# A mixture of experts behind a graph layer: two result banks by tile and last-layer weights split an expert ahead

## The chip, the core and the metric

The kernel runs on one core of one Trainium2 chip. The metric is the device time of one execution in microseconds (us). The engines are called TensorE (PE in the rows), VectorE (DVE), ScalarE (ACT), GpSimd (POOL) and SyncE (SP). Each takes its instructions in the order in which the program lists them and waits on semaphores, counters that other engines or finished transfers raise.

## The reference

A graph of 6250 nodes with 256 features and 100000 edges passes through two layers; each adds the result of a graph attention and then of a mixture of experts to the features. The change lies in the first mixture (six experts with three weight matrices of 256 x 256, the two best experts for each node):

```python
def _L0_ffn_ref(features, router_w1, router_b1, router_w2, router_b2, expert_w1, expert_b1, expert_w2, expert_b2, expert_w3, expert_b3):
    rh = jax.nn.relu(features @ router_w1 + router_b1)
    expert_logits = jax.nn.softmax(rh @ router_w2 + router_b2, axis=-1)
    top_w, top_i = jax.lax.top_k(expert_logits, TOP_K)
    routing_weights = jax.nn.softmax(top_w, axis=-1)
    h1 = jax.nn.relu(jnp.einsum('bsd,edh->bseh', features, expert_w1) + expert_b1)
    h2 = jax.nn.relu(jnp.einsum('bseh,ehf->bsef', h1, expert_w2) + expert_b2)
    expert_out = jnp.einsum('bsef,efo->bseo', h2, expert_w3) + expert_b3
    sel = jnp.take_along_axis(expert_out, top_i[:, :, :, None], axis=2)
    return jnp.sum(sel * routing_weights[..., None], axis=2)
...
x = x + _L0_gnn_ref(_layernorm(x, axis=-1), edge_index, ...)
x = x + _L0_ffn_ref(_layernorm(x, axis=-1)[None], ...)[0]
x = x + _L1_gnn_ref(_layernorm(x, axis=-1), edge_index, ...)
x = x + _L1_ffn_ref(_layernorm(x, axis=-1)[None], ...)[0]
```

## The kernel before

The program is a row of stages, each a block that all engines enter and leave together: `setup`, `project` with tags a0 and a1, `experts` with tag e0, `project` b0, `attention`, `project` b1, `experts` with tag e1. `experts` is written once for both mixtures; the argument `deep` is true for the first (tag e0, three matrices an expert) and false for the second.

The stage before has written each node's row to the places of its two experts in DRAM, so that the rows of an expert stand together and are cut into tiles of 256 rows (`MT`), two blocks of 128 (`SUB`). A tile has one expert. Its number, its first row and whether it begins a new expert are read from a table in memory (`field`, line 1151; `expert`, `begins`). In this execution the first stage has 52 tiles and five changes of expert, which are called switches here.

All products are taken in three parts: each operand is held as a rounded high part and a low part, and `product` (line 1291) multiplies high by high, high by low and low by high. So every set of weights is split into high and low before it is used, and so is every activation.

Each engine runs its own list over the tiles, by hand shifted against the others:

- TensorE (`trip`, line 1343): in the trip of tile r it does the first layer of tile r+2 (`first`), the transposes of tile r+4 (`turn`), the second layer of tile r+1 (`middle`) and the last layer of tile r (`final`, line 1330). `final` waits until the second activations are ready, until VectorE has copied the results of tile r-1 out (`o_ready`), and, by expert, until the last-layer weights are split (`wl_split`). Its products go to two PSUM banks, `pO[0]` for the first 128 rows and `pO[1]` for the others, the same two for every tile.
- ScalarE makes the high parts of the activations, of the transposed rows and of the first and second weights.
- VectorE (`trip`, line 1506) makes the low parts: of the rows of tile r+3 (`x_out`, writes `e_xT_low`), of the first activations of tile r+2, of the second activations of tile r+1, between them copies the row indices of tile r+4 out of the row buffer (`shares`), and ends the trip with `o_out(r)` (line 1489): wait until a result buffer is free (`ob_free`), copy the indices (`e_to`, line 1493), wait for `tile_done`, add the bias and write the result to `e_ob` (line 1498), which raises `o_ready`.
- SyncE loads the rows of a tile (`e_xs`, line 1277, 257 KB) as soon as `shares` has freed the buffer.
- GpSimd (`trip`, line 1230) waits for `tile_done` of tile t. Where tile t+1 begins an expert, it splits that expert's last-layer weights (`split_last`: a copy, line 1220, and a subtraction, line 1222) into the one pair of buffers `WL`, and starts the loads of the next expert's last and middle weights. Then it waits until the scatters of tile t-1 have landed (`landed`), raises `ob_free` (lines 1249 and 1252), and, when `o_ready` allows, writes tile t's two halves of 128 rows to DRAM by two indirect transfers, the scatters (line 1196), which send rows to the places that `e_to` lists.

Semaphores start above zero (`lift`), so that the first waits pass; `freed(eng, sem, n)` waits for n + 1.

Of the kernel before, what the change touches and what calls it, by code (L numbers as in the profile page):

```python
# [12 lines left out]
P = 128  # L13
# [54 lines left out]
def freed(eng, sem, n):  # L68

    eng.wait_ge(sem, n + 1)  # L70
# [1014 lines left out]
def experts(K, tag, E, H, func, deep):  # L1085
# [8 lines left out]
    D = 2 if deep else 1  # L1094
    RING = 2 if deep else 4
    NP = 1 if deep else 2
    W = K.weights[tag]
    with ExitStack() as stack:
# [6 lines left out]
        WM = parts("WM", [P, HC, H]) if deep else None  # L1105
        WL = parts("WL", [P, HC, DIM])
        rawA, rawM, rawL = W.raw["a"], W.raw.get("m"), W.raw["l"]
# [13 lines left out]
        pH = [pb(f"pH{n}", [P, 512]) for n in range(4)]  # L1121
        pO = [pb(f"pO{n}", [P, 512]) for n in range(2)]

# [47 lines left out]
        def blocks(w, p):  # L1171

            n = HC // NP
            return w[:, p * n:(p + 1) * n, :]

        with nc.Block() as block:
            @block.gpsimd
            def _(gp):
# [8 lines left out]
                def scatter(t, b):  # L1187

                    for s in range(SUB):
                        freed(gp, o_ready, t * SUB + (s + 1))  # L1190
                        if not deep and s > 0:
                            gp.wait_ge(sent[s - 1], t * 16 + 16)
                        gp.sem_inc(passed, 1)
                        at = bass.IndirectOffsetOnAxis(ap=to[b][:, s:s + 1], axis=0)
                        if deep:
                            gp.indirect_dma_start(K.YS, at, ob[b][:, s, :], None).then_inc(sent[s], 16)  # L1196
                        else:
                            gp.indirect_dma_start(K.out, at, ob[b][:, s, :], None, bounds_check=NODES - 1, oob_is_err=False,  # L1198
                                                  compute_op=ALU.add).then_inc(sent[s], 16)
# [15 lines left out]
                def split_last(e):  # L1215

                    gp.wait_ge(W.loaded["l"], e * 16 + 16)
                    gp.sem_inc(passed, 1)
                    for p in range(NP):
                        nc.gpsimd.tensor_copy(blocks(WL[0], p), blocks(rawL, p)).then_inc(wl_high, 1)  # L1220
                        gp.wait_ge(wl_high, e * NP + (p + 1))
                        nc.gpsimd.tensor_tensor(blocks(WL[1], p), blocks(rawL, p), blocks(WL[0], p), ALU.subtract).then_inc(wl_split, 1)  # L1222

# [6 lines left out]
                def trip(i, b):  # L1230
# [4 lines left out]
                    with begins(gp, t + 1):  # L1235
                        e = expert(gp, t + 1)
                        split_last(e)
                        next_last(e)
                        if deep:
                            next_middle(e)  # L1240
                        else:
                            next_first(e)
                    if deep:
# [12 lines left out]
                for w, done, n in (("a", wa_split, NP), ("l", wl_split, NP), ("m", wm_split, 1)):  # L1256
                    if w != "m" or deep:
                        gp.wait_ge(done, n + 1)
                        W.load(gp, w, 1)
                if deep:  # L1260
                    with begins(gp, 1):
                        next_first(expert(gp, 1))
# [27 lines left out]
            def _(pe):  # L1290
# [39 lines left out]
                def final(t, b):  # L1330
                    e = expert(pe, t)
                    act_in = (mT if deep else hT)[b]
                    unit_done(pe, ml_ready if deep else fl_ready, t * HC + (HC - 1))
                    freed(pe, o_ready if deep else scaled_ready, t * SUB)
                    for k in range(HC):
                        if k % (HC // NP) == 0:
                            freed(pe, wl_split, e * NP + (k // (HC // NP) + 1))
                        for s in range(SUB):
                            last = product(pO[s][:, 0:DIM], [a[:, k, s * P:(s + 1) * P] for a in act_in],
                                           [w[:, k, :] for w in WL], k == 0, k == HC - 1)  # L1340
                    last.then_inc(tile_done, 1)
# [27 lines left out]
            def _(act):  # L1369
# [29 lines left out]

                def scale(t):  # L1400

# [4 lines left out]
                    for s in range(SUB):  # L1406
                        nc.scalar.activation(scaled[:, s, :], pO[s][:, 0:DIM], ACT.Copy,
                                             scale=share[:, at, s:s + 1].rearrange("p o s -> p (o s)")).then_inc(scaled_ready, 1)

                def trip(i, b, begin, between, end):  # L1410
# [19 lines left out]
                    if end and not deep:  # L1430
                        scale(r)

# [19 lines left out]
            def _(v):  # L1452
# [36 lines left out]
                def o_out(t, b):  # L1489
# [6 lines left out]
                    for s in range(SUB):  # L1496
                        if deep:
                            V.tensor_tensor(ob[b][:, s, :], pO[s][:, 0:DIM], W.bias["l"][:, bass.ds(e, 1), :].rearrange("p o d -> p (o d)"),  # L1498
                                            ALU.add).then_inc(o_ready, 1)
                            continue  # L1500
# [22 lines left out]

                lift(v, (wa_split, wm_split, xT_ready, share_ready, to_ready, o_ready))
                v.sem_inc(fl_ready, RING)
# [345 lines left out]
```

## Time and profile before

| what | us |
|---|---|
| three timed runs | 2794.5, 2798.22, 2798.76; median 2798.22 |
| profiled execution, its own time | 2794.99 |
| span of that execution in the trace | 2793.4 |
| TensorE busy | 2048.5 (73%) |
| VectorE busy | 1540.9 (55%) |
| ScalarE busy | 998.2 (36%) |
| GpSimd busy | 1478.4 (53%) |

The span is the time that the trace covers; the execution's own time is 1.6 us longer. Times in the rows below count from the span's start. The first expert stage fills about 420 to 737 us. In a row of the timeline the bracket at the end tells how long the engine sat idle before the instruction and what ended that; "issue" means that nothing the profile shows was waited for. Buffer numbers are left out of names, so `e_pO` is either bank. The name `e_` stands for either expert stage; times and the operand `e_mT`, which only the first has, tell them apart. A transfer's time to landing runs from its issue to the semaphore of the last part.

### The profile page before, as it was taken

The page shows a single profiled execution, that of the slowest core. Times are in us where ns is not written, and L with a number is a line of the kernel's source. Part 1 is how long each engine was busy: PE and PEld are TensorE (multiplying, and loading weights), DVE is VectorE, ACT ScalarE, POOL GpSimd, SP SyncE. Part 2 cuts the span into 40 slices and gives each one's busy share as a digit, 9 for nine tenths or more (in the row PEclk, how much of TensorE's full clock was granted, in tenths as well). Part 3 has the DMA queues.
Part 4 walks back from the last instruction along what each step waited for, and adds up shares of the span by engine and source line. Part 5 has one row for each costly group of instructions (what it writes and reads, how often), then busy time and mean ns, then how long its engine had stood idle before and what let it go on. Part 6 is the DMA issues. An engine that isn't in the chain of part 4 may idle for free. (4 is left out here: it accounts for less than half of the span.)

```text
span 2793.4 us, 55782 instructions
## 1 busy us (share of the span) xinstructions
PE 2048.5 (73%) x13130; PEld 1841.3 (66%) x13131; DVE 1540.9 (55%) x4163; ACT 998.2 (36%) x2712; POOL 1478.4 (53%) x1463
## 2 busy tenths in 40 slices
PE   2623317989475887877888788886636999999997
PEld 1422217988354666666666666664526999999997
DVE  5456535555483556555555555565644554565544
ACT  1333316766241111111111111111524666565664
POOL 1157753434204777777777777775572343334323
PEclk9855558999796888888888888888557999999999
DMA  6312233333353444444444444444452243333331
GB/s 156 108 43 76 76 104 110 108 98 106 121 185 85 113 112 114 114 112 113 115 112 113 113 113 112 112 114 105 142 179 79 38 101 47 72 66 71 70 49 21
DMA packets 232421, 279.34 MB, mean 100 GB/s; under 512 B 103017, under 2 KB 186580, under 8 KB 232140
## 3 DMA queue, kind: packets, MB, share of 16 engines
q0 software_dynamic: 82384, 201.42, 27.5%
q1 hardware_dynamic: 149222, 76.64, 10.8%
q10 hardware_dynamic: 776, 0.89, 0.1%
q14 instruction: 30, 0.25, 0.0%
q8 instruction: 9, 0.15, 0.0%
HBM read 202.11 MB, written 78.46 MB: 100 GB/s over the span
## 5 line engine op out<-in xcount | busy, mean ns | idle before, releaser
L1675 POOL DMA_INDIRECT at_G<-h_as,at_idx x850 | 806.5, 949 | 269.5 <-issue 266.5
L1826 PE MATMUL at_pAgg<-at_G,at_OH 128*128 128x260 f32 x1700 | 540.9, 484 | 160.2 <-DVE at_ACC L1724 94.5
L1826 PEld LDWEIGHTS at_pAgg<-at_G,at_OH 128*128 128x128 f32 x1700 | 403.9, 245 | 261.4 <-DVE at_G L1706 181.4
L1198 POOL DMA_INDIRECT out_dram<-e_ob,e_to x108 | 171.5, 1588 | 401.1 <-DMA out_dram<-e_ob,e_to 190.9
L1390 ACT ACTIVATE e_full<-e_pH,g_bias_hidden 128x256 f32<-128x256 f32 x640 | 321.5, 502 | 108.4 <-PE e_pH L1295 89.3
L1784 ACT ACTIVATE at_OT<-at_pTr 128x384 f32<-128x384 f32 (+1 forms) x300 | 125.7, 470 | 655.8 <-PE at_pTr L1811 655.5
L1706 DVE TENSOR_TENSOR at_G<-at_G,at_pIds 128x1536 f32<-128x1536 f32 x150 | 249.9, 1666 | 153.0 <-ACT at_pIds L1791 153.0
L1471 DVE TENSOR_TENSOR e_hT_low<-e_full,e_hT_high 128x256 fp32r<-128x256 f32 x536 | 258.3, 495 | 108.2 <-ACT e_hT_high L1391 107.4
L1293 PE MATMUL e_pH<-e_xT_high,e_WA_high 128*128 128x256 f32 x1072 | 309.3, 289 | 6.8 <-DVE e_WA_low L1466 4.6
L1295 PE MATMUL e_pH<-e_xT_high,e_WA_low 128*128 128x256 f32 x1072 | 303.5, 283 | 0.0
L1294 PE MATMUL e_pH<-e_xT_low,e_WA_high 128*128 128x256 f32 x1072 | 303.5, 283 | 0.0
L1391 ACT ACTIVATE e_hT_high<-e_pH,g_bias_hidden 128x256 fp32r<-128x256 f32 x536 | 274.3, 512 | 0.0
L1293 PE MATMUL e_pO<-e_WL_high,e_hT_high 128*128 128x256 f32 x864 | 249.8, 289 | 5.8 <-POOL e_WL_low L1222 4.2
L1295 PE MATMUL e_pO<-e_WL_high,e_hT_low 128*128 128x256 f32 x864 | 244.1, 282 | 0.0
L1294 PE MATMUL e_pO<-e_WL_low,e_hT_high 128*128 128x256 f32 x864 | 243.2, 282 | 0.0
L1819 PEld LDWEIGHTS at_pAd<-at_cur,at_OT 128*128 128x128 f32 x1700 | 207.3, 200 | 43.6 <-ACT at_OT L1784 43.6
L1819 PE MATMUL at_pAd<-at_cur,at_OT 128*128 128x8 f32 x1700 | 211.1, 261 | 31.8 <-ACT at_OT L1784 31.8
L1293 PEld LDWEIGHTS e_pH<-e_xT_high,e_WA_high 128*128 128x128 f32 x1072 | 204.8, 191 | 11.3 <-issue 8.4
L1294 PEld LDWEIGHTS e_pH<-e_xT_low,e_WA_high 128*128 128x128 f32 x1072 | 205.0, 191 | 0.0
L1295 PEld LDWEIGHTS e_pH<-e_xT_high,e_WA_low 128*128 128x128 f32 x1072 | 204.5, 191 | 0.0
L1196 POOL DMA_INDIRECT expert_out<-e_ob,e_to x104 | 103.6, 996 | 168.8 <-DVE e_ob L1498 89.2
L1293 PEld LDWEIGHTS e_pO<-e_WL_high,e_hT_high 128*128 128x128 f32 x864 | 162.6, 188 | 10.3 <-POOL e_WL_low L1222 6.3
(311 smaller groups left out, 3843.4 us busy)
## 6 DMA issues: line engine op xcount, KB each, us to landing
e_xs<-slot_rows_e SPq DMA_DIRECT2D x55, 261.0 KB
e_xs<-slot_rows_e SPq DMA_DIRECT2D x54, 257.0 KB
at_G<-h_as,at_idx POOLq DMA_INDIRECT x850
b_rows<-expert_out SPq DMA_DIRECT2D x14, 896.0 KB, 7.3
g_raw_first<-in_L_ffn_W_dram POOLq DMA_DIRECT2D x8, 1024.0 KB, 8.3
g_raw_last<-in_L_ffn_W_dram POOLq DMA_DIRECT2D x8, 1024.0 KB, 6.3
xt_ar<-a_og SPq DMA_DIRECT2D x7, 910.0 KB, 4.3
h_as<-b_og SPq DMA_DIRECT2D x7, 910.0 KB
```

The costliest lines, as they stand in the source:

```text
L1198: gp.indirect_dma_start(K.out, at, ob[b][:, s, :], None, bounds_check=NODES - 1, oob_is_err=False, compute_op=ALU.add).then_inc(sent[s], 16)
L1293: nc.tensor.matmul(out, left[0], right[0], start=start, stop=False)
L1294: nc.tensor.matmul(out, left[0], right[1], start=False, stop=False)
L1295: return nc.tensor.matmul(out, left[1], right[0], start=False, stop=stop)
L1390: nc.scalar.activation(full[n][:, :], pH[n][:, 0:MT], func, bias=at)
L1391: nc.scalar.activation(to[b][0][:, u, :], pH[n][:, 0:MT], func, bias=at).then_inc(h_done, 1)
L1471: V.tensor_tensor(to[b][1][:, u, :], full[base + u % RING][:, :], to[b][0][:, u, :], ALU.subtract).then_inc(l_done, 1)
L1675: gp.indirect_dma_start(G[j][:, c, :], None, K.T1, bass.IndirectOffsetOnAxis(ap=idx[j][:, c:c + 1], axis=0)).then_inc(gathered[j], 16)
L1706: V.tensor_tensor(rows, rows, ex, ALU.mult).then_inc(msg_ready, 1)
L1784: nc.scalar.activation(OT[j][:, a:z, :].rearrange("n c p -> n (c p)"), pTr[h][:, 0:(z - a) * P], ACT.Copy).then_inc(ot_ready, 1)
L1819: last = nc.tensor.matmul(pAd[j][:, 8 * c:8 * c + 8], OT[j][:, c, :], cur[:, :], start=True, stop=True)
L1826: last = nc.tensor.matmul(pAgg[:, 0:DIM + 4], OH[j][:, c, :], G[j][:, c, :], start=(j == 0 and c == 0), stop=(j == NJ - 1 and c == CHUNKS[ ...
```

## The change

In the stage with tag e0 three things change; the other expert stage keeps its instructions.

- The results of even tiles go to bank `pO[0]` and of odd tiles to `pO[1]`, the two blocks of 128 rows side by side in one bank. The order of `final` turns: all products of the first block, then all of the second. `o_ready` starts two higher, so that `final(r)` waits for the copies of tile r-2 instead of r-1; GpSimd's wait on `o_ready` is raised by the same two.
- `WL` holds two experts, in halves by the expert's number. TensorE takes the half by an address from a register.
- GpSimd splits, at the switch to expert e, the last-layer weights of expert e+1, and then loads those of e+2. The weights of expert 1 are split, and those of expert 2 loaded, ahead of the loop.

```diff
--- before.py
+++ after.py
@@ -1093,6 +1093,7 @@
     RING = 2 if deep else 4
+    AHEAD = SUB if deep else 0
@@ -1103,7 +1104,8 @@
-        WL = parts("WL", [P, HC, DIM])
+        NL = 2 if deep else 1
+        WL = parts("WL", [P, NL * HC, DIM])
@@ -1119,7 +1121,11 @@
-        pO = [pb(f"pO{n}", [P, 512]) for n in range(2)]
+        pO = [pb(f"pO{n}", [P, SUB, DIM]) for n in range(2)]
+
+        def result(b, s):
+
+            return pO[b][:, s, :] if deep else pO[s][:, 0, :]
@@ -1173,6 +1179,13 @@
+        def half(w, e):
+
+            if not deep:
+                return w
+            at = slice(e % 2 * HC, (e % 2 + 1) * HC) if isinstance(e, int) else bass.ds((e % 2) * HC, HC)
+            return w[:, at, :]
@@ -1187,7 +1200,7 @@
-                        freed(gp, o_ready, t * SUB + (s + 1))
+                        freed(gp, o_ready, t * SUB + (s + 1 + AHEAD))
@@ -1217,9 +1230,10 @@
                     for p in range(NP):
-                        nc.gpsimd.tensor_copy(blocks(WL[0], p), blocks(rawL, p)).then_inc(wl_high, 1)
+                        high, low = (blocks(half(w, e), p) for w in WL)
+                        nc.gpsimd.tensor_copy(high, blocks(rawL, p)).then_inc(wl_high, 1)
                         gp.wait_ge(wl_high, e * NP + (p + 1))
-                        nc.gpsimd.tensor_tensor(blocks(WL[1], p), blocks(rawL, p), blocks(WL[0], p), ALU.subtract).then_inc(wl_split, 1)
+                        nc.gpsimd.tensor_tensor(low, blocks(rawL, p), high, ALU.subtract).then_inc(wl_split, 1)
@@ -1234,11 +1248,14 @@
                         e = expert(gp, t + 1)
-                        split_last(e)
-                        next_last(e)
                         if deep:
+                            with gp.If(e < E - 1):
+                                split_last(gp.snap(e + 1))
+                                next_last(gp.snap(e + 1))
                             next_middle(e)
                         else:
+                            split_last(e)
+                            next_last(e)
                             next_first(e)
@@ -1258,6 +1275,10 @@
+                if deep:
+                    split_last(1)
+                    gp.wait_ge(wl_split, 3)
+                    W.load(gp, "l", 2)
                 if deep:
                     with begins(gp, 1):
                         next_first(expert(gp, 1))
@@ -1330,14 +1351,15 @@
+                    at = [pe.snap((e % 2) * HC + k) for k in range(HC)] if deep else None
                     unit_done(pe, ml_ready if deep else fl_ready, t * HC + (HC - 1))
                     freed(pe, o_ready if deep else scaled_ready, t * SUB)
-                    for k in range(HC):
-                        if k % (HC // NP) == 0:
+                    for n in range(HC * SUB):
+                        k, s = (n % HC, n // HC) if deep else (n // SUB, n % SUB)
+                        if s == 0 and k % (HC // NP) == 0:
                             freed(pe, wl_split, e * NP + (k // (HC // NP) + 1))
-                        for s in range(SUB):
-                            last = product(pO[s][:, 0:DIM], [a[:, k, s * P:(s + 1) * P] for a in act_in],
-                                           [w[:, k, :] for w in WL], k == 0, k == HC - 1)
+                        right = [w[:, bass.ds(at[k], 1), :].rearrange("p o d -> p (o d)") if deep else w[:, k, :] for w in WL]
+                        last = product(result(b, s), [a[:, k, s * P:(s + 1) * P] for a in act_in], right, k == 0, k == HC - 1)
@@ -1495,7 +1517,7 @@
-                            V.tensor_tensor(ob[b][:, s, :], pO[s][:, 0:DIM], W.bias["l"][:, bass.ds(e, 1), :].rearrange("p o d -> p (o d)"),
+                            V.tensor_tensor(ob[b][:, s, :], result(b, s), W.bias["l"][:, bass.ds(e, 1), :].rearrange("p o d -> p (o d)"),
                                             ALU.add).then_inc(o_ready, 1)
@@ -1521,7 +1543,7 @@
-                lift(v, (wa_split, wm_split, xT_ready, share_ready, to_ready, o_ready))
+                lift(v, (wa_split, wm_split, xT_ready, share_ready, to_ready) + (o_ready,) * (1 + AHEAD))
...
```

`blocks` and `parts` are unchanged; the lines left out hand `b` through to ScalarE's `scale`, which only the other stage calls.

TensorE, `final` of an even tile in the loop, before: `e0_pO0` and `e0_pO1` are the banks, `phase0_22` is `o_ready`, `phase0_5` is `wl_split`.

```order
L70 REGISTER_ALU [waits phase0_22]
L1293 MATMUL e0_pO0<-e0_WL_high,e0_mT0_high 128x256 [waits phase0_5]
L1294 MATMUL e0_pO0<-e0_WL_low,e0_mT0_high 128x256
L1295 MATMUL e0_pO0<-e0_WL_high,e0_mT0_low 128x256
L1293 MATMUL e0_pO1<-e0_WL_high,e0_mT0_high 128x256
L1294 MATMUL e0_pO1<-e0_WL_low,e0_mT0_high 128x256
L1295 MATMUL e0_pO1<-e0_WL_high,e0_mT0_low 128x256
```

The same place after the change:

```order
L70 REGISTER_ALU [waits phase0_22]
L1314 ISA [waits phase0_5]
L1314 MATMUL e0_pO0<-e0_WL_high,e0_mT0_high 128x256
L1315 REGISTER_ALU
L1315 MATMUL e0_pO0<-e0_WL_low,e0_mT0_high 128x256
L1316 MATMUL e0_pO0<-e0_WL_high,e0_mT0_low 128x256
L1314 ISA
L1314 MATMUL e0_pO0<-e0_WL_high,e0_mT0_high 128x256
L1315 REGISTER_ALU
L1315 MATMUL e0_pO0<-e0_WL_low,e0_mT0_high 128x256
L1316 MATMUL e0_pO0<-e0_WL_high,e0_mT0_low 128x256
L1314 MATMUL e0_pO0<-e0_WL_high,e0_mT0_high 128x256
```

The two blocks no longer take turns in two banks: six products in a row write the first block, six the second, and every one of an even tile writes `e0_pO0`. Four register steps have come between the products of the first block.

GpSimd in the loop, at a switch, before: the split of the expert that begins, then the load of the next one's last weights (`phase0_4` is `wl_high`, `g_e0_loaded_l` the load's semaphore).

```order
L1217 ISA
L1220 CAST e0_WL_high<-g_raw_last 128x512 [waits g_e0_loaded_l]
L1221 REGISTER_ALU
L1222 TENSOR_TENSOR e0_WL_low<-g_raw_last,e0_WL_high 128x512 [waits phase0_4]
L70 REGISTER_ALU
L1227 COMPARE_AND_BRANCH [waits phase0_5]
L1069 ISA
L1069 DMA g_raw_last<-in_L0_ffn_expert_w3_dram 128x2x256
```

After the change:

```order
L1252 COMPARE_AND_BRANCH
L1230 ISA
L1234 ISA [waits g_e0_loaded_l]
L1234 COPY e0_WL_high<-g_raw_last 128x512
L1235 REGISTER_ALU
L1236 REGISTER_ALU [waits phase0_4]
L1236 TENSOR_TENSOR e0_WL_low<-g_raw_last,e0_WL_high 128x512
L70 REGISTER_ALU
L1241 COMPARE_AND_BRANCH [waits phase0_5]
L1069 ISA
L1069 DMA g_raw_last<-in_L0_ffn_expert_w3_dram 128x2x256
```

The split stands in the same place behind one more branch and works on the expert after; five rows have to do with its address and that branch.

GpSimd ahead of the loop, before: the split of expert 0 and the loads for expert 1.

```order
L1220 CAST e0_WL_high<-g_raw_last 128x512 [waits g_e0_loaded_l]
L1222 TENSOR_TENSOR e0_WL_low<-g_raw_last,e0_WL_high 128x512 [waits phase0_4]
L1069 DMA g_raw_first<-in_L0_ffn_expert_w1_dram 128x2x256 [waits phase0_1]
L1069 DMA g_raw_last<-in_L0_ffn_expert_w3_dram 128x2x256 [waits phase0_5]
L1069 DMA g_raw_first<-in_L0_ffn_expert_w2_dram 128x2x256 [waits phase0_3]
```

After the change:

```order
L1234 CAST e0_WL_high<-g_raw_last 128x512 [waits g_e0_loaded_l]
L1236 TENSOR_TENSOR e0_WL_low<-g_raw_last,e0_WL_high 128x512 [waits phase0_4]
L1069 DMA g_raw_first<-in_L0_ffn_expert_w1_dram 128x2x256 [waits phase0_1]
L1069 DMA g_raw_last<-in_L0_ffn_expert_w3_dram 128x2x256 [waits phase0_5]
L1069 DMA g_raw_first<-in_L0_ffn_expert_w2_dram 128x2x256 [waits phase0_3]
L1234 CAST e0_WL_high<-g_raw_last 128x512 [waits g_e0_loaded_l]
L1236 TENSOR_TENSOR e0_WL_low<-g_raw_last,e0_WL_high 128x512 [waits phase0_4]
L1069 DMA g_raw_last<-in_L0_ffn_expert_w3_dram 128x2x256 [waits phase0_5]
```

One split, with a wait for the load just started, and one load have been added in front of the loop.

## Rows read from the trace of the kernel before

**Rows 1.** The page's first line.
```profile
span 2793.4 us, 55782 instructions
```

**Rows 2.** Instructions that write `e_pO`, 437 to 735 us: duration ns min/median/max, first, last.
```profile
L1293 PE MATMUL e_pO<-e_WL_high,e_mT_high x208: 277/281/583, 437.3 to 721.9; 128*128 128x256 f32 x104
```

**Rows 3.** Waits of TensorE, 437 to 735 us: total us, times, longest.
```profile
PE e_pO L1293 <- DVE e_ob L1498: 12.9, 18, 1.4
PE e_pO L1293 <- POOL e_WL_low L1222: 11.4, 5, 4.9
```

**Rows 4.** Windows of the scatters alone: us, POOL busy (count), granted clock, DMA, GB/s.
```profile
460.23:484.26 24.03, 7.87 (x9) 1.00 0.37 99
492.07:555.94 63.87, 26.51 (x26) 0.99 0.34 106
555.94:564.33 8.39, 2.18 (x3) 1.00 0.52 151
564.33:642.25 77.92, 25.46 (x26) 1.00 0.32 92
642.25:650.06 7.81, 1.98 (x2) 0.78 0.44 135
650.06:698.93 48.87, 19.97 (x20) 1.00 0.34 106
698.93:706.11 7.18, 1.92 (x3) 1.00 0.32 93
706.11:729.70 23.59, 9.71 (x11) 0.90 0.17 61
```

**Rows 5.** Line 1196's scatters: 492.07 to 545, then 564.33 to 642.25 us.
```profile
DMA to landing us min/median/max: 2.4/2.4/2.5
DMA to landing us min/median/max: 3.6/3.7/3.8
```

**Rows 6.** Timeline, slow pace: start, us, engine, operation [idle before, releaser].
```profile
605.61 0.17 DVE L1493 COPY e_to<-e_to_all 128x2 int32 x1 [3.10 <-POOLq L1249]
606.39 0.97 POOL L1196 DMA_INDIRECT expert_out<-e_ob,e_to  x1 [3.78 <-DVE e_ob L1498]
607.67 0.97 POOL L1196 DMA_INDIRECT expert_out<-e_ob,e_to  x1 [0.30 <-issue]
608.04 0.38 SPq L1277 DMA_DIRECT2D e_xs<-slot_rows_e  x1
611.61 0.17 DVE L1493 COPY e_to<-e_to_all 128x2 int32 x1 [3.02 <-POOLq L1252]
```

**Rows 7.** Timeline, fast pace.
```profile
505.98 0.38 SPq L1277 DMA_DIRECT2D e_xs<-slot_rows_e  x1
506.33 0.97 POOL L1196 DMA_INDIRECT expert_out<-e_ob,e_to  x1 [2.47 <-issue]
508.07 0.17 DVE L1493 COPY e_to<-e_to_all 128x2 int32 x1 [1.29 <-issue]
```

**Rows 8.** Timeline around three switches of expert: TensorE, VectorE, POOL, SyncE's queue.
```profile
488.55 0.58 PE L1293 MATMUL e_pO<-e_WL_high,e_mT_high 128*128 128x256 f32 x1 [4.89 <-POOL e_WL_low L1222]
491.26 0.17 DVE L1493 COPY e_to<-e_to_all 128x2 int32 x1 [4.82 <-POOLq L1252]
492.07 1.04 POOL L1196 DMA_INDIRECT expert_out<-e_ob,e_to  x1 [1.21 <-DVE e_ob L1498]
495.24 0.38 SPq L1277 DMA_DIRECT2D e_xs<-slot_rows_e  x1
560.82 0.38 PE L1293 MATMUL e_pO<-e_WL_high,e_mT_high 128*128 128x256 f32 x1 [0.50 <-POOL e_WL_low L1222]
646.56 0.58 PE L1293 MATMUL e_pO<-e_WL_high,e_mT_high 128*128 128x256 f32 x1 [4.85 <-POOL e_WL_low L1222]
```

**Rows 9.** Line 1149, 564.33 to 642.25 us: a register step of TensorE's queue, ns.
```profile
L1149 PEldq FUSED_REGOPS  x13: 42/47/47, 566.3 to 638.0; - x13
```

**Rows 10.** Timeline, POOL's first scatter of the stage.
```profile
444.27 1.05 POOL L1196 DMA_INDIRECT expert_out<-e_ob,e_to  x1 [19.07 <-DVE e_ob L1498]
```

More of the change, by code:

```diff
@@ L1398, in x_highs, with scale @@
                     nc.scalar.activation(xT[b][0][:, :, :], pX[b][:, :, :], ACT.Copy).then_inc(x_high, 1)
-                def scale(t):
+                def scale(t, b):
                     at = slice(t, t + 1) if isinstance(t, int) else bass.ds(t, 1)
@@ L1406, in scale @@
                     for s in range(SUB):
-                        nc.scalar.activation(scaled[:, s, :], pO[s][:, 0:DIM], ACT.Copy,
+                        nc.scalar.activation(scaled[:, s, :], result(b, s), ACT.Copy,
                                              scale=share[:, at, s:s + 1].rearrange("p o s -> p (o s)")).then_inc(scaled_ready, 1)
@@ L1430, in trip @@
                     if end and not deep:
-                        scale(r)
+                        scale(r, b)
                 act.sem_inc(fh_ready, RING)
```

## The prediction

> **What bounds the kernel now.** I read the page first, for the span [rows 1], then the views of the first expert stage, the only part of the program that the diff changes. In its instruction list the last result matmul starts at 721.9 us [rows 2]; the last scatter pair of GpSimd (POOL) starts at 729.70 us, the end of the last window of [rows 4]. The stage, 52 tiles long, is ended by the scatters, not by TensorE.
>
> The table of waits names the two stalls that the edits aim at: TensorE waits 12.9 us in 18 cases for the result copy `e_ob` and 11.4 us in 5 cases for the last-layer split `e_WL_low` [rows 3]. The question is what stands behind them. Between its split trips, POOL does per tile two scatters, waits until both have landed, frees a result buffer (`ob_free`) and goes on. The windows over the scatter instructions alone, cut at starts of a tile's first scatter, show two paces of this loop: 4 tiles in 24.03 us (6.01 us a tile), 13 tiles in 63.87 us (26 scatters, 4.91), 13 tiles in 77.92 us (5.99), 10 tiles in 48.87 us (4.89), and 5 without row loads at the end in 23.59 us (4.72) [rows 4]. The scatters' time to landing, median, is 2.4 us in the fast stretch up to 545 us and 3.7 us in the slow window from 564.33 us [rows 5]. The difference, 1.3 us, is the larger part of 5.99 - 4.91.
>
> The timeline shows why. In the slow stretch VectorE's `e_to` waits 3.1 us for POOL's release (605.61), starts the moment it comes, and the row load `e_xs`, which SyncE issues when VectorE has copied out the indices, follows 2.43 us later (608.04). POOL's first scatter, released by the same event, starts at 606.39; so the load is issued 1.65 us into the pair, with the second scatter (607.67), and the second scatter lands late; the next release comes late by the same amount, and the next tile repeats it (`e_to` at 611.61, after a wait of 3.0 us) [rows 6]. In the fast stretch VectorE comes later than the release (`e_to` at 508.07 waits 1.29 us for nothing but its own instruction stream), and the load (505.98) goes out 0.35 us ahead of the first scatter (506.33) and is out of the way [rows 7]. So the slow pace is a loop of POOL, VectorE and the row load that feeds itself whenever VectorE arrives before POOL; TensorE is not in it. Its `e_ob` waits are an effect: the `e_ob` that it waits for is itself late.
>
> The Trainium skill, DMA: Bandwidth & Descriptors, section "Issuing engines are not separate DMA queues", says that transfers started by different engines run on the same DMA engines and interleave. The 2.4 against 3.7 us agree with it, and by it no edit on TensorE would shorten the slow pace.
>
> What ended the slow pace in this run? The first result matmul after each split waited 4.89 us (488.55), 0.50 us (560.82) and 4.85 us (646.56) in the three middle switches [rows 8]. After the long waits came the fast windows (492.07 and 650.06), after the short one the slow window (564.33) [rows 4]. The long stall of TensorE made VectorE late again: at the first one the release came at 491.26, but the row load went out only at 495.24, 3.17 us after the scatter at 492.07 [rows 8], behind the pair.
>
> **The change, part by part.** *Split one expert ahead.* POOL's work at a switch keeps its place and length; it only works on the following expert. The waits on `e_WL_low` go, 11.4 us on TensorE. What is late next: TensorE runs final of the new expert's first tile at once, VectorE is at its `e_to` before the release at 491.26, as before, but now the result is there, so its run of instructions is the one of [rows 6]: load at 491.26 + 2.43 = 493.69 us, which is 1.62 us after the scatter at 492.07. That is the slow offset (1.65), not the one that led to the fast window (3.17). So the slow pace starts at 492.07 and nothing later in the stage breaks it: every later switch is without its stall as well, and TensorE, at under 4.91 us a tile, always stays ahead of 5.99.
>
> Priced by windows, from the scatter at 492.07 to the last pair at 729.70:
> - 13 intervals 492.07 to 555.94: 13 x 5.99 = 77.9 for 63.9, +14.0 us.
> - switch interval 555.94 to 564.33: 7.81 (the switch at 642.25, which came out of the slow pace) for 8.39, -0.6 us.
> - 13 intervals to 642.25: as they are, 0; the switch 642.25 to 650.06: 7.81, 0.
> - 10 intervals 650.06 to 698.93: 59.9 for 48.9, +11.0 us.
> - 698.93 to 706.11: no expert is left to split ahead, so a plain slow interval, 5.99 for 7.18, -1.2 us.
> - last 5 intervals, row loads over: 0.
>
> Sum +23.2 us. The tiles before 492.07 keep their times: from the second on, the pace there is POOL's.
>
> *Result banks.* TensorE may run final of a tile while the previous result is still being copied. That saves part of the 12.9 us on TensorE [rows 3], worth nothing on the path while POOL is slower: the next tile's first layer needs VectorE's `e_xT_low`, which stands in VectorE's stream behind the same `e_ob`. So 0; the cover is the POOL loop, and without it the edit would give at most those 12.9 us.
>
> *Addresses from registers.* The order gives four register steps more among a tile's 12 result products and two address computations ahead. The nearest row is a register step of TensorE's queue, 47 ns [rows 9]: 6 x 0.047 = 0.3 us a tile if none overlaps. TensorE has 5.99 - 4.91 = 1.1 us to spare a tile, so 0; uncovered, 52 x 0.3 = 15 us; below nothing is excluded since nothing is taken away. On POOL some five such steps at four switches: at most 1 us; I take 0.
>
> *Start.* One split and one load more stand before the loop, and the split waits for its load to land; queued behind it are the loop's first trip and a load of first-layer weights, which nobody needs yet. POOL waited there 19.07 us for the first result (444.27) [rows 10]; 0, bounded by -1 and +2 us for a load beside the first row loads.
>
> The profiled execution took 2794.99 us (span 2793.4 us): 2794.99 + 23.2 = 2818.2 us. The median of the runs before, 2798.22, lies 3.2 us above it, and by it the sum would be 2821.4. I take 2820 us, between them.
>
> **The rivals**, each from 2820 - 23.2 = 2796.8 us.
> *A, TensorE is the bound, faster.* If the slow pace is made by TensorE's late start of final, both edits end it everywhere: the slow window's 13 intervals come down to 4.91 (-14.0 us), the switch at 555.94 to 7.81 (-0.6), the last switch to 4.72 (-2.5), and the 4 intervals from 460.23 to 4.91 (-4.4): 2775 us. It decides from the point where VectorE reaches `e_to` after POOL's release, not before. For it: the waits of [rows 3]. Against it: in the slow pace `e_to` waits for POOL's release, not for TensorE [rows 6], and the scatters land 1.3 us later there [rows 5]. The Trainium skill, Perfetto Trace Analysis, section "Optimizing Tensor Performance", advises to rotate matmul groups through PSUM banks so that one group's evacuation overlaps the next group's matmuls; that is this rival. In the fast windows the trace leaves it next to nothing: POOL's loop alone takes 4.72 us even where no row loads are left [rows 4].
> *B, locked only in part.* At one switch something else of VectorE's (its share of the weight splits) is late enough to set the fast offset again, and one of the two fast windows stays: 2820 - 11.0 or - 14.0, 2809 or 2806 us. For it: offsets of -0.35 and 3.17 us are fast and 1.65 slow, so some 2 us decide.
> *C, it comes out even.* The paces only change places: slow where it was fast, fast from 564.33 to 642.25: +14.0 + 11.0 - 14.0 - 1.8 at the switches, 2806 us; with the stretch ahead of 492.07 fast as well, 2802 us.
> *D, the register steps count.* In the fast pace TensorE has no slack; if A held, 15 us would come back: 2790 us.
>
> **How the numbers follow.** Slow pace locked to the end 0.66 (own range 2813 to 2828: the sum by either base, 2818.2 or 2821.4, with 5.9 to 6.08 us in each of the 24 intervals that turn slow, 2 us each way, and 3 to 4 us for the start's bounds and for the runs before, which lie 2794.5 to 2798.76 us); B and the slower half of C 0.11; even 0.07; A 0.12, D 0.04. A measurement of this kernel can tell about 0.2% (5.6 us) from no change. Faster 0.16, same 0.07, slower 0.77. The range that leaves out no more than 2 in 10 reaches from 2797 to 2832 us: the locked case, B and C; A and D lie under it.
>
> **What would show it.** Right: no wait of TensorE on `e_WL_low`; `e_to` waits about 3 us for POOL in nearly every tile from the second expert on; scatter pairs 5.99 us apart through to the last five; the second scatter landing in 3.7 us throughout; TensorE's waits moved from the result products to the first-layer products, behind `e_xT_low`; last pair near 753 us. Wrong: pairs 4.9 us apart after 492 us, or `e_to` without a wait there, means that VectorE's burst is not the compact one I assume, and then A or B holds; a result matmul group that takes longer than the same group before means D.

## The result, and the profile after

The changed kernel takes 2822.03 us (median of 7 runs, 2817.99 to 2825.47), the kernel before 2796.76 us (8 runs, 2794.5 to 2798.76): a ratio of 1.0091 with a 95% interval of 1.0079 to 1.0102, so 25 us slower. The forecast was 2820 us. The profiled execution of the changed kernel took 2823.99 us; the first line of its page answers [rows 1]:

```profile
span 2822.0 us, 56003 instructions
```

The span grew by 28.6 us. The windows over the scatters alone (line 1209 now), cut at the same scatter pairs as [rows 4] except that the ten intervals from 664.64 us stand in two pieces, have the columns us, POOL busy (count), granted clock, DMA share, GB/s:

```profile
461.45:485.31 23.86, 7.79 (x8) 1.00 0.34 101
493.29:571.22 77.93, 25.33 (x26) 0.96 0.32 91
571.22:579.22 8.00, 1.97 (x2) 1.00 0.45 131
579.22:657.19 77.97, 25.32 (x26) 1.00 0.33 91
657.19:664.64 7.45, 1.97 (x3) 1.00 0.35 104
664.64:718.47 53.83, 17.57 (x18) 0.94 0.31 92
718.47:723.40 4.93, 2.16 (x3) 1.00 0.27 84
723.40:728.23 4.83, 1.94 (x2) 1.00 0.31 88
728.23:751.98 23.75, 9.89 (x11) 0.87 0.18 64
```

Thirteen tiles take 77.93 us where they took 63.87 [rows 4]: the stretch that was fast now has the slow pace, 5.99 us a tile. The next thirteen keep it, and so do nine of the ten intervals that follow (53.83 us, 5.98 a tile). From 718.47 us on the pace is fast.

The table of waits of TensorE, 437 to 762 us (total us, times, longest), answers [rows 3]:

```profile
PE e_pH L1314 <- DVE e_xT_low L1480: 32.1, 28, 3.0
PE e_pH L1314 <- DVE e_WA_low L1488: 12.5, 5, 3.2
```

The waits for `e_ob` and `e_WL_low` are gone, as the edits intend. In their place TensorE waits 32.1 us for the next tile's `e_xT_low`, which VectorE does after the same late result copy. VectorE's table says whom it waits for, in 44 of 52 tiles:

```profile
DVE e_to L1515 <- POOLq L1266: 64.5, 22, 3.8
DVE e_to L1515 <- POOLq L1269: 62.0, 22, 5.0
```

One turn of the loop in the timeline (start, us, engine, operation, idle before and its releaser), to be laid beside [rows 6], and the landing times of the two scatters in it:

```profile
608.34 0.17 DVE L1515 COPY e_to<-e_to_all 128x2 int32 x1 [3.19 <-POOLq L1266]
609.13 0.97 POOL L1209 DMA_INDIRECT expert_out<-e_ob,e_to  x1 [3.86 <-DVE e_ob L1520]
610.40 0.97 POOL L1209 DMA_INDIRECT expert_out<-e_ob,e_to  x1 [0.30 <-issue]
610.77 0.38 SPq L1298 DMA_DIRECT2D e_xs<-slot_rows_e  x1
614.25 0.17 DVE L1515 COPY e_to<-e_to_all 128x2 int32 x1 [2.93 <-POOLq L1269]
```

```profile
DMA to landing us min/median/max: 2.4/3.0/3.6
```

The row load goes out 1.64 us after the first scatter, as in [rows 6]; the first scatter lands in 2.4 us, the second, which it runs beside, in 3.6. In the kernel before, the trace has a landing time for the second scatter of each pair alone, so the 2.4 and 3.7 us of [rows 5] are times of second scatters; the 3.6 us here agrees with them. The pace is the same, 5.99 us, as POOL waits for the later of the two.

### The profile page after: what moved, and what is told of

It reads as the page before. It is cut to its first block and busy times, and to the rows that moved or that the text cites. A ratio compares the mean times of both kernels' runs of the same rounds, so it can differ in the third digit from the quotient of the medians.

```text
span 2822.0 us, 56003 instructions
## 1 busy us (share of the span) xinstructions
PE 2052.1 (73%) x13130; PEld 1843.9 (65%) x13131; DVE 1537.9 (54%) x4163; ACT 997.9 (35%) x2712; POOL 1478.3 (52%) x1463
```

## The experiments

Four theories stand in the expectations. **L** is the prediction's: POOL's scatter pair, VectorE's wait for the release and the row load beside the second scatter make a loop that keeps itself slow, and a long stall of TensorE at a change of expert had ended it. **T**: TensorE is the bound. **R**: the register addresses cost the time. **G**: the scatters land late by themselves. The kernels were timed with the kernel before on the same chip (medians of 2797.55 to 2798.62 us there).

| kernel | median us | ratio to before, 95% interval |
|---|---|---|
| changed kernel | 2822.03 | 1.0091, 1.0079 to 1.0102 |
| e1 result banks alone | 2796.12 | 0.9991, 0.9981 to 1.0001 |
| e2 split ahead alone | 2823.30 | 1.0092, 1.0075 to 1.0108 |
| e3 changed, row load later | 2777.68 | 0.9927, 0.9911 to 0.9944 |
| e5 changed, scatters ahead | 2766.78 | 0.9887, 0.9871 to 0.9904 |
| e6 before, scatters ahead | 2768.31 | 0.9895, 0.9880 to 0.9910 |
| e7 changed, e3 and e5 | 2764.46 | 0.9883, 0.9866 to 0.9900 |
| e8 split ahead, scatters ahead | 2780.48 | 0.9935, 0.9922 to 0.9949 |
| e9 changed, narrow row load | 2778.58 (one run) | |
| e10 banks, scatters ahead | 2760.88 | 0.9866, 0.9850 to 0.9883 |
| e11 as e10, row load later | 2762.76 | 0.9871, 0.9854 to 0.9887 |
| e12 changed, added work | 2801.29 | 1.0001, 0.9973 to 1.0030 |

**Which edit costs it: e1 and e2.** e1 keeps the banks and puts the split back; e2 keeps the split ahead and puts the banks back. Of e1 one line is shown; the others put the split's place, its loads and the plain addresses of the kernel before back.

```diff
 e1:
-        NL = 2 if deep else 1
+        NL = 1
...
 e2:
-    AHEAD = SUB if deep else 0
+    AHEAD = 0
-            return pO[b][:, s, :] if deep else pO[s][:, 0, :]
+            return pO[s][:, 0, :]
...
-                        k, s = (n % HC, n // HC) if deep else (n // SUB, n % SUB)
+                        k, s = n // SUB, n % SUB
```

> The changed kernel with the split of the last-layer weights put back where it was (one copy of the weights, each expert's split at its own switch, no register addresses); the two result banks stay. Theory L (the slow pace is a loop of GpSimd's scatters, VectorE and the row load, and only a long TensorE stall at a switch breaks it): the two long waits on the split come back, 4 to 5 us each, at the second and the fourth switch, and behind each of them a fast stretch of scatter pairs 4.7 to 4.9 us apart; time 2794 to 2804 us, within 0.3% of the kernel before. Rival T (TensorE is on the path, and the new bank order makes it late): the slow pace stays and the time is 2815 to 2825 us. Rival R (the register addresses cost the time): 2795 to 2800 us as well, but then the split-ahead alone must show TensorE's last-layer products stretched.

> The changed kernel with the results back in two banks that every tile uses (two blocks in turn, TensorE waits for the copies of the tile before); the split an expert ahead and the register addresses stay. Theory L: no wait on the split, so nothing breaks the slow pace; pairs 5.9 to 6.1 us apart from the first switch to about the 45th tile, time 2815 to 2826 us, the same as the changed kernel. TensorE waits for the result copy again, about 1 us a tile, and that costs nothing. Rival T (the banks are what made it slow): 2795 to 2803 us. Rival R (register addresses): about 2820 us too, with last-layer product groups longer than before.

Both came out as L expected. The whole loss is in the split. Windows of e1's scatters, then of e2's:

```profile
492.64:555.33 62.69, 26.21 (x26) 0.99 0.34 108
563.53:641.00 77.47, 25.47 (x27) 0.98 0.32 92
648.82:698.40 49.58, 20.74 (x20) 0.99 0.34 105
```

```profile
491.10:568.61 77.51, 25.39 (x26) 0.98 0.32 91
576.61:654.45 77.84, 25.35 (x26) 0.98 0.33 91
```

With its stalls back, e1 has the fast, slow and fast stretches of [rows 4] again; its TensorE waits for the split 11.7 us in 5 cases. e2, without them, is slow throughout. The banks by themselves change nothing that can be measured. That speaks against T: TensorE lost its wait for the split in e2, and in e1 that for `e_ob`, and neither gained. R isn't excluded by e2 alone, since e2 has the register addresses too; e3 and e5, which keep them, exclude it.

**What keeps the pace slow: e3, e9 and e5.** e3 moves the copy that lets SyncE issue the next row load behind the second layer's copies in VectorE's stream. e9 leaves every instruction in its place and makes the load small: from the third tile on it leaves out 241 of the 257 columns of each row, and only its times are used. e5 leaves the load and lets POOL issue tile t's pair before it waits for the landing of tile t-1's.

```diff
 e3, VectorE's trip:
-                        shares(r + (D + 2), (b + D) % 2)
+                        if not deep:
+                            shares(r + (D + 2), (b + D) % 2)
...
+                    if deep and begin:
+                        shares(r + (D + 2), (b + D) % 2)
                     if end:
 e9, SyncE's load in the first stage, from the third tile on:
-                    sp.dma_start(xs[b][:, :, :], XS[bass.ds(r0, MT), :].rearrange("(s p) d -> p s d", p=P)).then_inc(x_in[b], 16)
+                    cols = slice(TO - 15, TO + 1) if deep and not (isinstance(i, int) and i == 0) else slice(0, WIDE0 if deep else WIDE1)
+                    sp.dma_start(xs[b][:, :, cols], XS[bass.ds(r0, MT), cols].rearrange("(s p) d -> p s d", p=P)).then_inc(x_in[b], 16)
 e5, POOL's trip (semaphores of even and odd tiles apart):
+                    if deep:
+                        scatter(t, b)
                     if b == 0:
                         with gp.If(i > 0):
-                            landed(t)
+                            landed(i if deep else t, sent_odd if deep else sent)
...
-                    scatter(t, b)
+                    if not deep:
+                        scatter(t, b)
...
```

> The changed kernel with one move on VectorE: the index copy that lets SyncE load the next rows stands behind the second-layer low parts, not ahead of them, some 0.75 us later in each tile, so that the row load is issued about 2.5 us behind the first scatter and not 1.65 us. Nothing on TensorE, ScalarE or GpSimd changes. Theory L: the second scatter lands about 1.3 us sooner, the loop breaks, pairs 4.7 to 5.1 us apart, some 40 intervals shorter by 0.9 to 1.2 us: 2775 to 2790 us. Rival T (TensorE or its register addresses set the pace): no change, 2818 to 2826 us. Rival G (GpSimd's wait is long for its own sake, the load has nothing to do with it): no change either, the second scatter still lands in 3.7 us.

> The changed kernel whose row load, from the third tile on, fetches 16 of the 257 columns (the scatter indices among them) at the same place in every queue, so that 64 bytes of each row move for 1028; the rows' other columns stay those of the first tiles, and only the first expert stage's times are read. Theory L (the row load of 257 KB beside the second scatter makes it land late): second scatter of a pair lands in 2.4 to 2.6 us, pairs 4.7 to 4.95 us apart from the second expert on, 493 us to the last pair in 215 to 225 us for 258.7. Theory G (the scatters land late by themselves at this pace, or VectorE's order makes the pace): 3.7 us and 5.99 us a tile stay. If it stays late because of the load's 256 packets and not their bytes, this run would look like G while e3 does not.

> The changed kernel with GpSimd's loop turned: a tile's two scatters are issued before, not behind, the wait for those of the tile ahead to have landed (semaphores by even and odd tiles keep the two apart). The work is the same. Theory L: landing leaves GpSimd's path, its loop takes some 3.5 us, VectorE never waits 3 us for a result buffer, TensorE's 4.75 to 4.85 us a tile become the pace, and switches of 2 to 3 us of GpSimd work are hidden: the last pair near 695 to 705 us in place of 752, time 2765 to 2778 us. Rival T: TensorE's pace is the 5.97 us, no gain, 2815 to 2826 us. Rival G: the landing itself is slow, and the gain is smaller, 2795 to 2810 us.

e3 and e5 came out within L's ranges. e3's windows of the thirteen tiles of two experts:

```profile
488.35:551.52 63.17, 26.01 (x27) 1.00 0.35 108
559.66:622.87 63.21, 26.00 (x27) 1.00 0.35 107
```

The load now goes out some 3 us after the first scatter, the pairs land in 2.4 us, both experts run at 4.86 us a tile, and none of the later ones is slow. But e3 also reorders VectorE, and e9 doesn't. One turn of it, with the landing times:

```profile
590.58 0.17 DVE L1516 COPY e_to<-e_to_all 128x2 int32 x1 [1.90 <-POOLq L1266]
591.37 0.97 POOL L1209 DMA_INDIRECT expert_out<-e_ob,e_to  x1 [2.57 <-DVE e_ob L1521]
592.65 0.97 POOL L1209 DMA_INDIRECT expert_out<-e_ob,e_to  x1 [0.30 <-PE e_pO L1317]
593.03 0.38 SPq L1299 DMA_DIRECT2D e_xs<-slot_rows_e  x1
595.42 0.17 DVE L1516 COPY e_to<-e_to_all 128x2 int32 x1 [1.85 <-POOLq L1269]
```

```profile
DMA to landing us min/median/max: 2.4/2.5/2.5
```

VectorE still waits for the release and the load still goes out 1.66 us after the first scatter, the slow pace's very offset; only the load has 16 KB for 257. The second scatter lands in 2.5 us for 3.6, and the turn is 4.84 us long for 5.91. VectorE's instructions are the same ones. So the bytes of the load make the difference; from 486.82 us to the last pair's first scatter at 705.56 it is 218.7 us for 258.7, inside L's 215 to 225. G is out. The Trainium skill, DMA: Bandwidth & Descriptors, section "Issuing engines are not separate DMA queues", says that transfers from different engines share the same DMA engines; the 2.5 against 3.6 us of this pair agree with it.

e5 shows what is behind the loop. VectorE's table of waits:

```profile
DVE e_to L1523 <- POOLq L1269: 10.2, 6, 2.9
DVE e_to L1523 <- POOLq L1272: 7.7, 4, 2.6
```

Only 10 of 52 tiles wait for POOL, and TensorE is the bound: in the window 564.34 to 611.18 us, ten tiles, it is busy 45.8 of 46.8 us, 4.68 a tile. The last pair starts at 697.50 us for 751.98.

**That a stall set the fast pace: e12.** If it did, adding work must make the changed kernel faster.

```diff
+                        if deep and not isinstance(i, int):
+                            with begins(v, r):
+                                for _ in range(3):
+                                    V.memset(idle[:, _, :], 0.0)
                         shares(r + (D + 2), (b + D) % 2)
...
```

> The changed kernel with three useless fills of VectorE added, once an expert, after its first tile's first-layer copies and ahead of the copy that lets the row load go: some 3 us of delay (an estimate from the 0.68 us of a 512-wide copy) at each switch and nothing else. Theory L (a stall at the switch is what set the fast pace): the row load goes out over 3 us after the first scatter, the second scatter lands in 2.4 us, and the 13 tiles of an expert take 61 to 66 us for 77.9 after each switch: 2780 to 2797 us, faster for added work. If the fast pace doesn't hold, as TensorE without its waits lets VectorE catch up with GpSimd again, part of it: 2797 to 2815 us. Theories T (TensorE is the bound) and G (the scatters are late by themselves): no faster than the changed kernel, 2820 to 2835 us.

It came out as the second case, in part. Three fills of 0.91 us for each expert made the kernel 20.7 us faster than the changed one (2801.29 for 2822.03 us; the ten runs, 2782.5 to 2815.63, all lie below the lowest time on record of the changed kernel, 2817.49). Windows of its scatters:

```profile
491.52:554.50 62.98, 25.45 (x26) 1.00 0.37 112
563.29:578.96 15.67, 5.94 (x6) 1.00 0.43 131
578.96:637.77 58.81, 19.79 (x20) 0.97 0.31 85
645.38:693.65 48.27, 16.00 (x17) 0.96 0.33 97
```

After the first switch the pace is fast for a whole expert, after the second for three tiles (5.2 us a tile) and then slow but for the last two intervals (4.75 and 5.37 us), after the third slow at once (8 tiles at 6.03), and fast again from 693.65 us on. So a stall can set the fast pace, and the pace need not last. The runs spread over 33 us where those of the changed kernel spread over 8, so how long it lasts seems to change from run to run; one of them was traced. Why it held after one switch and not after another isn't settled.

**What the edits are worth without the loop: e6, e8, e10, e7, e11.** e6 is the kernel before with e5's edit; e8 has the split ahead added, e10 the banks, e5 both. e7 and e11 add e3's edit to e5 and e10.

> The kernel before the change, with the one edit of e5 (GpSimd issues a tile's scatters before it waits for the landing of the tile before). Question: is the change worth something once GpSimd's loop is off the path? Theory L (the loop covered TensorE's stalls, and they count when it is gone): slower than e5 (2766.8 us) by up to the two waits of the kernel before, 12.9 us for e_ob and 11.4 us for e_WL_low, so 2772 to 2791 us, with both waits still in the table of waits. Theory N (the two edits are worth nothing in any surroundings): as e5, 2763 to 2770 us.

> The split one expert ahead alone (results in the banks of before) with e5's scatters ahead. Theory L: the 11.4 us of e_WL_low are gone, the waits for e_ob stay: between e5 and e6, 2768 to 2780 us, by 11.4 us under e6. If it is as e5 (within 2 us) the banks are worth nothing here either; if it is as e6 the split is worth nothing.

> The result banks alone (split of the last-layer weights as before, so no register addresses) with e5's scatters ahead; it completes the four: neither edit (e6, 2768.3 us), split alone (e8, 2780.5), both (e5, 2766.8). If the register steps on TensorE's result products cost time only where its queue has just waited for a result bank, which e8's trace suggests, this one is as e5: 2762 to 2770 us. If they cost some 12 us in any surroundings (rival D of the prediction) and the banks gain as much, this one is near 2755 us. If it is over 2772 us, the split's wait counts without the split made ahead.

> The changed kernel with e5's and e3's edits together: scatters ahead of the wait, and the row load later. Theory L: the two take away the same loop, and with the first TensorE is the bound, so the second adds nothing: 2763 to 2770 us. Rival (the row load costs something besides, or VectorE's order costs TensorE something): under 2760, or over 2772 us.

> e10 with e3's later row load: as e10, within 4 us, since GpSimd's loop is off the path already; e7 against e5 gave 2.3 us.

e6's expectation under L missed: 2768.31 us, where the two waits uncovered said 2772 to 2791. It lies in N's range, but N, by which the edits are worth nothing anywhere, falls with e8 and e10 below. With POOL early, the waits shrink by themselves. TensorE's table in e6, then in e8:

```profile
PE e_pO L1301 <- DVE e_ob L1506: 2.7, 4, 1.1
PE e_pO L1301 <- POOL e_WL_low L1223: 2.3, 5, 0.6
```

```profile
PE e_pO L1322 <- DVE e_ob L1528: 7.1, 7, 1.7
PE e_pH L1322 <- issue: 3.7, 19, 0.3
PE e_pO L1322 <- issue: 1.0, 5, 0.3
```

POOL reaches its split earlier, and the 11.4 us of [rows 3] are 2.3. So there is little for the split ahead to remove, and e8's expectation failed in its sign: with the split ahead e8 is 12.2 us slower than e6. e8's table has a wait for nothing but TensorE's own instruction stream, 24 times; e2, the other kernel with register steps and the old banks, has it 26 times (7.9 us). Two of e8's in the timeline, at the start of a tile's result products and behind them:

```profile
594.30 0.38 PE L1322 MATMUL e_pO<-e_WL_high,e_mT_high 128*128 x1 [0.18 <-issue]
596.14 0.38 PE L1322 MATMUL e_pH<-e_xT_high,e_WA_high 128*128 128x256 f32 x1 [0.16 <-issue]
```

The first stands where TensorE works out the addresses, the second right behind the products that have the register steps among them. In e5 and e7, which have the same steps and no wait for a bank, the table has no such wait. From pair 7 of the stage, counted from 0 (the one at 492.07 us in the kernel before), to the last one (44 intervals) e6 takes 215.6 us, e8 224.0, e10 210.6, e5 208.7: with the old banks the split ahead and its register steps cost 8.4 us, with the new ones they cost nothing that shows. That they are hidden when TensorE's queue runs ahead of its matmuls, and show when it has waited, fits these rows; it is not shown, as no run changed the steps alone. Over the whole program the split ahead gains nothing with the new banks either: e5 is 5.9 us slower than e10 by the medians, 6.1 us by the spans. Its 44 intervals are 1.9 us shorter, but its pair 7 starts 1.4 us later, 2.2 us more pass between the last pair and the next stage, and the unchanged rest took 4.4 us longer, which these runs can't attribute.

The banks, worth nothing in e1, are worth 7.4 us in e10 (2760.88 for 2768.31) and 13.7 in e5 (2766.78 for 2780.48). The Trainium skill, Perfetto Trace Analysis, section "Optimizing Tensor Performance", advises to rotate matmul groups through PSUM banks; the runs agree where TensorE is the bound (e6 to e10) and not where POOL's loop is (e1). e7 and e11 came out as L expected: the two ways of ending the loop don't add up. e10, the banks without the split ahead and with the scatters ahead, has the lowest median, 0.9866 of before (0.9850 to 0.9883); e11 can't be told from it. e10's 2760.88 us lie 1.1 us below the range of the case in which the steps cost only behind a wait for a bank, and 5.9 above the 2755 of the other.

## Why the prediction held, and where it didn't

Term by term, from pair 7 to the last, the sum of +23.2 us against the two sets of windows (us):

| term | predicted | measured |
|---|---|---|
| 13 intervals of the second expert | +14.0 | 77.93 - 63.87 = +14.1 |
| switch | -0.6 | 8.00 - 8.39 = -0.4 |
| 13 intervals of the third | 0 | 77.97 - 77.92 = +0.1 |
| switch | 0 | 7.45 - 7.81 = -0.4 |
| 10 intervals | +11.0 | 53.83 + 4.93 - 48.87 = +9.9 |
| last change of expert | -1.2 | 4.83 - 7.18 = -2.4 |
| last 5 | 0 | 23.75 - 23.59 = +0.2 |
| sum | +23.2 | +21.1 |

**The mechanism** was right where the bulk of the loss comes from: the loop, its offset of 1.65 us, the second scatter as what lands late (e9), and the split's stalls as what had ended it (e1, e2; e12 for an added stall). But the loop does not close "whenever VectorE arrives before POOL": in e3 and e9 VectorE waits for POOL too, and the pace is fast. What decides is whether the load's bytes move beside the second scatter. TensorE's new wait for `e_xT_low` was foreseen, and the last pair starts at 751.98 us, for about 753.

**"Nothing later in the stage breaks it"** failed, for 2.3 us. At the last change of expert another stall did what the split's had done. The first two rows are TensorE at the two changes ahead of it; then follow TensorE, VectorE, POOL and SyncE's queue there:

```profile
555.96 0.38 PE L1314 MATMUL e_pH<-e_xT_high,e_WA_high 128*128 128x256 f32 x1 [2.56 <-DVE e_WA_low L1488]
641.72 0.38 PE L1314 MATMUL e_pH<-e_xT_high,e_WA_high 128*128 128x256 f32 x1 [2.57 <-DVE e_WA_low L1488]
709.53 0.58 PE L1314 MATMUL e_pH<-e_xT_high,e_WA_high 128*128 128x256 f32 x1 [3.18 <-DVE e_WA_low L1488]
715.66 0.43 DVE L1493 TENSOR_TENSOR e_mT_low<-e_full,e_mT_high 128x256 fp32r<-128x256 f32 x1 [1.69 <-ACT e_mT_high L1413]
718.47 1.19 POOL L1209 DMA_INDIRECT expert_out<-e_ob,e_to  x1 [3.73 <-issue]
719.05 0.17 DVE L1515 COPY e_to<-e_to_all 128x2 int32 x1 [0.23 <-issue]
721.47 0.37 SPq L1298 DMA_DIRECT2D e_xs<-slot_rows_e  x1
```

The columns of the windows beside it are us, then busy us (count) of PE, PEld, DVE, ACT and POOL, granted clock, DMA share, GB/s:

```profile
700.00:706.00 6.00, 5.09 (x43) 4.89 (x43) 2.78 (x10) 3.47 (x9) 1.94 (x2) 1.00 0.33 88
706.00:712.00 6.00, 2.82 (x14) 2.62 (x14) 3.79 (x11) 2.62 (x7) 1.93 (x2) 0.69 0.28 88
712.00:718.00 6.00, 6.00 (x41) 6.00 (x40) 2.78 (x8) 3.55 (x9) 2.04 (x2) 0.74 0.28 88
```

TensorE waited 3.18 us for the first-layer weights, the granted clock fell from 1.00 (2.4 GHz) to means of 0.69 and 0.74, part of the time at 1.2 GHz, the second layer came late, VectorE waited for it, and its `e_to` at 719.05 no longer waits for POOL (0.23 us for its own stream): the load goes out 3.0 us after the scatter. At the two changes ahead of it TensorE waited 2.6 us for the same weights, the matmul behind took 0.38 us and not 0.58, and the pace stayed slow. Between those waits and this one, then, lay the difference; no run varied it alone. The prediction looked for stalls of the split alone; TensorE's waits for `e_WA_low`, which it had in no row, grew from 4.0 to 12.5 us in the stage.

**The start of the stage** was mis-sized, **and its end** stood in no term. Pair 7 starts 1.2 us later (493.29 for 492.07), inside the bounds of -1 to +2 where I took 0. Between the last pair and the next stage's first load lie 9.4 us for 7.2; these are that load's rows, before and after:

```profile
736.88 0.83 SPq L549 DMA_DIRECT2D b_w<-in_L_gnn_W_dram  x2
```

```profile
761.36 0.83 SPq L549 DMA_DIRECT2D b_w<-in_L_gnn_W_dram  x2
```

The gap is 9.4 us in all eight kernels profiled that make the split ahead and 7.2 in the five that don't, so those 2.2 us belong to that edit; what happens in them the trace doesn't show. The rest of the program, unchanged, took 2060.6 us for 2056.5. In the eight it lies between 2057.1 and 2061.6, in the five between 2054.9 and 2060.1: a difference that these runs can't attribute. So 21.1 + 1.2 + 2.2 + 4.1 = 28.6 us of span for this pair of executions; the medians differ by 25.3. That the median came 2 us from the forecast is in part luck: the 3.4 us of start and gap that the sum lacked stand against the 2.1 us by which its other terms were too large.

**The rivals.** A falls with the result and with e1: the slow pace is there though no result product waits for `e_ob`. B is what happened, for the two intervals from 718.47 us instead of a whole stretch; in e12 added fills of VectorE play that part. C did not happen. D is wrong for this change, whose result matmuls keep their median of 281 ns, but its price was near what e8 lost in other surroundings. The zero for the banks holds under the loop (e1); its bound without cover, at most the 12.9 us of [rows 3], was passed by e5 against e8 (13.7 us); that the banks hide the register steps there as well would explain it, and is not shown.

## What to carry to other kernels

Where two engines and a transfer release each other in a ring, a stall elsewhere can hold them in the better of two phases; before a stall is removed, look at what starts at what offset in the stretch right behind it and in one without the stall. Windows of the same length that differ by 20% with the same work in them are the sign of it. Take the ring apart first (here: issue before waiting for the older landing, or move the load off the pair), and only then ask which of the stalls were worth removing.

## What the runs showed of the hardware

A 257 KB load from SyncE's queue, issued 0.4 us after POOL's second scatter, delays that scatter's landing from 2.4 to 3.6 us; one of 16 KB at the same offset does not (2.5 us). Idle time of TensorE that waits for nothing the profile shows stands 24 and 26 times in the two kernels that have the register steps and wait for a result bank (e8, e2), and not in those that have the steps without that wait (e5, e7, e9 and the changed kernel; once in e3, three times in e12). And 2.7 us of added fills per expert took 20.7 us off the kernel that they were added to.
